# Mixer rows of layer 0 finished by tile inside the aggregation instead of in the output stage

**Trace summary.** One profiled execution on the slowest core, in us unless ns is written; L12 is line 12 of the kernel. 1 busy time (PEld: TensorE's weight loads), 2 busy tenths in 40 slices (PEclk: granted clock), 3 DMA queues, 4 the chain that ended last, 5 costly groups with the idle time before them and its releaser, 6 DMA issues. The chain is left out here.

```text
span 6405.1 us, 92725 instructions
## 1 busy us (share of the span) xinstructions
PE 4831.9 (75%) x22052; PEld 3567.0 (56%) x22053; DVE 4615.7 (72%) x8912; ACT 1909.4 (30%) x5438; POOL 3970.2 (62%) x4128
## 2 busy tenths in 40 slices
PE   1667667667666764699867767768778887999999
PEld 1445555555555553499535444445555556566666
DVE  8988787888887878633667666666676667776666
ACT  8322223333322322444410000012222215343333
POOL 0017777777777776155157777777777765555554
PEclk7778888888888887799978888887777778999999
DMA  2022222222222222322555555555555543000001
GB/s 61 21 48 58 56 57 57 57 57 57 57 57 57 57 57 66 120 71 70 159 140 144 139 138 139 141 143 148 147 147 144 145 136 94 5 5 5 10 5 40
DMA packets 383490, 530.81 MB, mean 83 GB/s; under 512 B 123365, under 2 KB 244290, under 8 KB 383362
## 3 DMA queue, kind: packets, MB, share of 16 engines
q0 software_dynamic: 139360, 299.13, 19.6%
q1 hardware_dynamic: 244002, 230.23, 12.2%
HBM read 472.51 MB, written 56.57 MB: 83 GB/s over the span
## 5 line engine op out<-in xcount | busy, mean ns | idle before, releaser
L892 POOL DMA_INDIRECT got<-table,st_idx x3232 | 3079.7, 953 | 1011.2 <-issue 902.2
L970 PE MATMUL ps_sum<-weighted,hot 128*128 128x260 f32 x6464 | 1854.7, 445 | 196.3 <-DVE acc L1042 192.5
L970 PEld LDWEIGHTS ps_sum<-weighted,hot 128*128 128x128 f32 x6464 | 1389.4, 226 | 610.0 <-DVE acc L1042 276.8
L1042 DVE TENSOR_TENSOR acc<-acc,ps_sum 128x260 f32 x1664 | 706.8, 425 | 736.0 <-PE ps_sum L970 585.3
L955 PE MATMUL ps_score<-score_split,hot_t 128*128 x3232 | 243.8, 185 | 942.2 <-DVE z L1022 916.8
L1034 DVE TENSOR_TENSOR weighted<-got,ps_weight 128x2048 f32<-128x2048 f32 x404 | 921.5, 2281 | 5.8 <-ACT weighted L930 0.8
L927 ACT ACTIVATE ps_weight<-z 128x32 f32<-128x32 f32 x404 | 81.2, 201 | 2644.5 <-DVE z L1022 2644.5
L955 PEld LDWEIGHTS ps_score<-score_split,hot_t 128*128 128x128 bf16 x3232 | 191.5, 100 | 1121.3 <-issue 1105.2
L993 DVE TENSOR_TENSOR hot<-ps_score,row_loc 128x1024 f32<-128x1024 f32 x404 | 491.9, 1218 | 3.4
L3134 PE MATMUL ps_yf<-ws_f,h2t 128*128 128x256 f32 x1568 | 348.8, 380 | 2.1 <-ACT h2t L3191 1.7
L3134 PEld LDWEIGHTS ps_yf<-ws_f,h2t 128*128 128x128 f32 x1568 | 297.2, 190 | 62.8 <-issue 18.9
(11 more groups left out here) (585 smaller groups left out, 8788.1 us busy)
## 6 DMA issues: line engine op xcount, KB each, us to landing
spread<-row_list SPq DMA_DIRECT2D x404, 256.0 KB
got<-table,st_idx POOLq DMA_INDIRECT x3232, 3.0
gate_xin<-ball_rows SPq DMA_DIRECT2D x98, 128.0 KB
got_y_e<-y_rows SPq DMA_DIRECT2D x10, 896.0 KB
table<-row_e SPq DMA_DIRECT2D x50, 130.0 KB, 3.0
ball_rows<-xt SPq DMA_DIRECT2D x10, 640.0 KB, 5.4
mix_xin<-ball_rows SPq DMA_DIRECT2D x49, 128.0 KB
xn_rows<-xs_m SPq DMA_DIRECT2D x49, 128.0 KB, 1.7
```

The lines of the kernel that those rows point to most:

```text
L892: pool.indirect_dma_start(got[:, r, k, :], None, table, bass.IndirectOffsetOnAxis(ap=st_idx[:, r, k:k + 1], axis=0))\
L970: last = nc.tensor.matmul(ps_g[:, p % 2, 0:AW], hot[:, r % 2, k, :], weighted[:, r % 2, k, :], start=(k == n * p), stop=(k == n * p + n - 1))
L1042: nc.vector.tensor_tensor(acc[:, ds(b * AW, AW)], acc[:, ds(b * AW, AW)], ps_g[:, p % 2, 0:AW], ALU.add).then_inc(added, 1)
```

**Old kernel.**

| what | us |
|---|---|
| median of 3 runs | 6399.69 (6396.32 to 6412.14) |
| the profiled execution: its time, its span | 6406.94, 6405.1 |
| sums added into `acc` by layer 0 (L1042), first | 474.7 |
| output stage on VectorE, first instruction (L1671) | 2502.81 |
| output stage, first addition into `x_res` (L1652) | 2557.34 |
| routing stage on VectorE, first instruction (L1803) | 2625.85 |
| VectorE busy, 1400 to 2400 us | 803.39 |
| ScalarE busy, 1400 to 2400 us | 298.20 |
| GpSimd busy, 1400 to 2400 us | 758.03 |

**Task.**

```python
def proj(x, c):                      # c = 1
    maxnorm = (1.0 - BALL_EPS) / jnp.sqrt(c)
    n = _norm(x)
    return jnp.where(n > maxnorm, x / n * maxnorm, x)
def expmap0(u, c):
    n = _norm(u)
    return jnp.tanh(sc * n) * u / (sc * n)
...
    fx_h = proj(expmap0(out, c), c)
    ft = jnp.transpose(logmap0(proj(fx_h, c), c), (1, 2, 0))
    ft = conv1d(ft, w_res, pad=0) + b_res[None, :, None]
    fx = proj(expmap0(jnp.transpose(ft, (2, 0, 1)), c), c)
...
xn = _layernorm(x, axis=-1)
x = x + _L0_gnn_ref(xn, ...) + _L0_mix_ref(xn[None], ...)[0]
x = x + _L0_ffn_ref(_layernorm(x, axis=-1)[None], ...)[0]   # gate logits, top 2 of 8 experts
```

**Change tried.**

`BallMix` now finishes a tile of the mixer's rows: in the turn after the linear map, the scale is taken from `s3` by a logarithm and an exponential, and applied with the bias as the rows leave PSUM; two steps later the squares of the tile are summed, and from them come the norm, its inverse and the tanh; a turn later the tile is multiplied by the factor and x is added, from a row tile that a DMA loaded. The output stage does this for the last tile alone, adds `acc` to `x_res` with no GpSimd work, does the normalization by the denominators within the tile loop, and keeps all gate logits in one PSUM bank, which one instruction reads at the end.

```diff
 # BallMix.load
+        if r == 3 and self.has(turn - 2):
+            if self.later_than(turn, 3):
+                sp.wait_ge(self.moved, turn - 2)
+            whole = self.x[0:(NT - 1) * P, :].rearrange("(t p) d -> t p d", p=P)
+            sp.dma_start(self.x_rows[:, :], whole[ds(turn - 2, 1), :, :].rearrange("o p d -> (o p) d")).then_inc(self.rows_in, 16)
 # BallMix.scalar
+        if r == 1 and self.has(t - 2):
+            act.wait_ge(self.g_kept, t - 1)
...
+            nc.scalar.activation(self.junk_x[:, :], self.g.x[:, ds(t - 2, 1), :]..., ACT.Square,
+                                 accum_out=self.mix.s4[:, :]).then_inc(self.s4_ready, 1)
...
+        if r == 3 and self.has(t - 1):
+            act.wait_ge(self.f3_ready, t)
...
+            nc.scalar.activation(self.ln3[:, :], self.f3[:, :], ACT.Ln).then_inc(self.logged3, 1)
+        if r == 3 and self.has(t - 2):
+            act.wait_ge(self.f4_ready, t - 1)
...
+            nc.scalar.activation(self.ln4[:, :], self.f4[:, :], ACT.Ln).then_inc(self.logged4, 1)
+        if r == 3 and self.has(t):
             act.wait_ge(self.logged, t + 1)
             nc.scalar.activation(self.eps[:, :], self.lnf[:, :], ACT.Exp, bias=self.log_eps[:, 0:1], scale=-0.5).then_inc(self.eps_ready, 1)
+        if r == 3 and self.has(t - 1):
+            act.wait_ge(self.logged3, t)
+            nc.scalar.activation(self.root3[:, :], self.ln3[:, :], ACT.Exp, bias=self.log_lim[:, 0:1], scale=-0.5).then_inc(self.root3_ready, 1)
+        if r == 3 and self.has(t - 2):
+            act.wait_ge(self.logged4, t - 1)
+            nc.scalar.activation(self.n4[:, :], self.ln4[:, :], ACT.Exp, scale=0.5).then_inc(self.n4_ready, 1)
+            nc.scalar.activation(self.inv4[:, :], self.ln4[:, :], ACT.Exp, scale=-0.5).then_inc(self.inv4_ready, 1)
+            act.wait_ge(self.n4_ready, t - 1)
+            nc.scalar.activation(self.th4[:, :], self.n4[:, :], ACT.Tanh).then_inc(self.th4_ready, 1)
 # BallMix.vector_first
+        if r == 0 and self.has(t - 3):
+            dve.wait_ge(self.th4_ready, t - 2)
+            dve.wait_ge(self.inv4_ready, t - 2)
+            nc.vector.scalar_tensor_tensor(self.factor4[:, :], self.th4[:, :], LIM, self.inv4[:, :], ALU.min, ALU.mult).then_inc(self.factor4_ready, 1)
+            dve.wait_ge(self.rows_in, t * 16 - 32)
+            dve.wait_ge(self.factor4_ready, t - 2)
+            part = self.g.x[:, ds(t - 3, 1), :].rearrange("p t d -> p (t d)")
+            nc.vector.scalar_tensor_tensor(part, part, self.factor4[:, 0:1], self.x_rows[:, :], ALU.mult, ALU.add).then_inc(self.moved, 1)
         if r == 0 and self.has(t - 2):
             dve.wait_ge(self.g_made, t - 1)
-            nc.vector.tensor_copy(self.g.x[:, ds(t - 2, 1), :]..., self.banks[:, 2, 0:D]).then_inc(self.g_kept, 1)
+            dve.wait_ge(self.root3_ready, t - 1)
+            nc.vector.scalar_tensor_tensor(self.g.x[:, ds(t - 2, 1), :]..., self.banks[:, 2, 0:D], self.root3[:, 0:1],
+                                           self.mix.br[:, :], ALU.mult, ALU.add).then_inc(self.g_kept, 1)
+        if r == 3 and self.has(t - 1):
+            dve.wait_ge(self.s3_ready, t)
...
+            nc.vector.tensor_scalar(self.f3[:, :], self.s3[:, :], ATANH_LIM ** 2, None, ALU.max).then_inc(self.f3_ready, 1)
+        if r == 3 and self.has(t - 2):
+            dve.wait_ge(self.s4_ready, t - 1)
...
+            nc.vector.tensor_scalar(self.f4[:, :], self.mix.s4[:, :], 1e-30, None, ALU.max).then_inc(self.f4_ready, 1)
 # stage_l0_out
-                for s in range(SUPS):
-                    a, b = s * SUP, min((s + 1) * SUP, NT - 1)
-                    sp.dma_start(x2[:, a:b, :], x[a * P:b * P, :].rearrange("(t p) d -> p t d", p=P)).then_inc(back[s], 16)
...
-                for t in range(NT):
...
-                    nc.gpsimd.tensor_tensor(a3[:, t, 0:D], a3[:, t, 0:D], x2[:, t, :], ALU.add).then_inc(joined, 1)
...
-                for t in range(NT):
-                    act.wait_ge(ft_ready, t + 1)
...
-                    nc.scalar.activation(junk[:, :], g.x[:, t, :], ACT.Square, accum_out=s4[:, t:t + 1]).then_inc(sq, 1)
...
-                            last = nc.tensor.matmul(ps_r[:, t % 2, 0:GATE_W], st[:, t % 2, c * P:(c + 1) * P], wl[:, c, :], start=(c == 0), stop=(c == 1))
+                            last = nc.tensor.matmul(ps_r[:, t * 8:t * 8 + GATE_W], st[:, t % 2, c * P:(c + 1) * P], wl[:, c, :], start=(c == 0), stop=(c == 1))
...
 # renew
-                        dve.wait_ge(joined, t + 1)
-                        nc.vector.scalar_tensor_tensor(g.x[:, t, :], g.x[:, t, :], s3[:, t:t + 1], a3[:, t, 0:D], ALU.mult, ALU.add).then_inc(x_new, 1)
+                        if t % SUP == 0:
+                            tell(t // SUP)
+                        dve.wait_ge(told, t // SUP + 1)
+                        if t == NT - 1:
+                            dve.wait_ge(last_moved, 1)
+                        nc.vector.tensor_tensor(g.x[:, t, :], g.x[:, t, :], a3[:, t, 0:D], ALU.add).then_inc(x_new, 1)
...
-                for t in range(NT):
-                    nc.vector.scalar_tensor_tensor(g.x[:, t, :], g.x[:, t, :], s3[:, t:t + 1], br[:, :], ALU.mult, ALU.add).then_inc(ft_ready, 1)
-                    if t % SUP == SUP - 1 and t < 4 * SUP:
-                        tell(t // SUP)
...
-                    if i >= 3:
-                        t = i - 3
-                        dve.wait_ge(rowed, t + 1)
-                        nc.vector.tensor_tensor(comb[:, t * 8:(t + 1) * 8], ps_r[:, t % 2, 0:8], bias[:, :], ALU.add).then_inc(row_ready, 1)
...
+                dve.wait_ge(rowed, NT)
+                nc.vector.tensor_tensor(comb[:, 0:NT * 8]..., ps_r[:, 0:NT * 8]..., bias[:, :].unsqueeze(1).to_broadcast([P, NT, 8]), ALU.add)
```

More of the change, by code:

```diff
@@ L1236, with __init__ @@
     TILES_ = NT
-    spans = ((1, 2, "second"), (2, NT - 1, "tiles"), (NT - 1, NT, "tiles"), (NT, NT + 1, "drain"))
+    spans = ((1, 2, "second"), (2, 3, "third"), (3, NT - 1, "tiles"), (NT - 1, NT, "tiles"), (NT, NT + 1, "drain"))
     M = 6
     CH = 3 * P
-    def __init__(self, nc, g, mix):
-        self.nc, self.g, self.mix = nc, g, mix
+    def __init__(self, nc, g, mix, x):
+        self.nc, self.g, self.mix, self.x = nc, g, mix, x
     def enter(self, own):
@@ L1267, in enter @@
         self.log_eps = sb("mix_log_eps", [P, 1])
+        self.log_lim = sb("mix_log_lim", [P, 1])
+        self.x_rows = sb("mix_x_rows", [P, D])
+        self.junk_x = sb("mix_junk_x", [P, D], BF16)
+        self.s3, self.f3, self.ln3, self.root3 = (sb(name, [P, 1]) for name in ("mix_s3c", "mix_f3", "mix_ln3", "mix_root3"))
+        self.f4, self.ln4, self.n4, self.inv4, self.th4, self.factor4 = (
+            sb(name, [P, 1]) for name in ("mix_f4", "mix_ln4", "mix_n4", "mix_inv4", "mix_th4", "mix_factor4"))
         self.banks = own.enter_context(nc.psum_tensor("ps_mix", [P, 3, 512], F32))
@@ L1275, in enter @@
         self.chain, self.logged, self.based = sem("mix_chain"), sem("mix_logged"), sem("mix_based")
+        self.f3_ready, self.logged3, self.root3_ready = sem("mix_f3_ready"), sem("mix_logged3"), sem("mix_root3_ready")
+        self.s4_ready, self.f4_ready, self.logged4, self.n4_ready = (
+            sem("mix_s4_ready"), sem("mix_f4_ready"), sem("mix_logged4"), sem("mix_n4_ready"))
+        self.inv4_ready, self.th4_ready, self.factor4_ready, self.moved, self.rows_in = (
+            sem("mix_inv4_ready"), sem("mix_th4_ready"), sem("mix_factor4_ready"), sem("mix_moved"), sem("mix_x_rows_in"))
     def has(self, t):
@@ L1286, in prepare @@
         self.nc.vector.memset(self.log_eps[:, :], math.log(1e-15)).then_inc(self.based, 1)
+        self.nc.vector.memset(self.log_lim[:, :], math.log(ATANH_LIM)).then_inc(self.based, 1)
     def load(self, sp, turn, r):
@@ L1380, in scalar @@
                 keep(j)
+        if r == 1 and self.has(t - 2):
+            act.wait_ge(self.g_kept, t - 1)
+            if self.later_than(t, 3):
+                act.wait_ge(self.f4_ready, t - 2)
+            nc.scalar.activation(self.junk_x[:, :], self.g.x[:, ds(t - 2, 1), :].rearrange("p t d -> p (t d)"), ACT.Square,
+                                 accum_out=self.mix.s4[:, :]).then_inc(self.s4_ready, 1)
         if r == 2 and self.has(t):
@@ L1385, in scalar @@
             if self.later_than(t, 2):
-                act.wait_ge(self.s3_ready, t - 1)
+                act.wait_ge(self.f3_ready, t - 1)
             nc.scalar.activation(self.junk_o[:, :], self.o[:, :, :].rearrange("p g e -> p (g e)"), ACT.Square,
-                                 accum_out=self.mix.s3[:, ds(t - 1, 1)]).then_inc(self.s3_ready, 1)
+                                 accum_out=self.s3[:, :]).then_inc(self.s3_ready, 1)
             act.wait_ge(self.o_turned, t)
@@ L1400, in scalar @@
             nc.scalar.activation(self.lnf[:, :], self.f2[:, :], ACT.Ln).then_inc(self.logged, 1)
+        if r == 3 and self.has(t - 1):
+            act.wait_ge(self.f3_ready, t)
+            if self.later_than(t, 2):
```

(88 more changed lines are left out.)

**After the run.** The edit saved 0.76% of the run time.

The changed kernel takes 6354.84 us in the median of 4 runs (6345.53 to 6359.30), against 6400.23 us in 4 runs of the kernel before: ratio 0.9924, 95% interval 0.9907 to 0.9941, 45.4 us less.

The account below looks back on a forecast made before the run. It took GpSimd's gather to bound the aggregation and VectorE the output stage's tile loop. 49 - 4 - 2 = 43 us gained, taken as 41 for unseen waits, gave 6359 us, between 6349 and 6382.

Parts of the forecast that it names:

- The work before the first addition into `x_res` falls away but for one normalization: Output stage of layer 0: path from the denominators' reciprocals to the first addition goes, except one normalization of 2.02 us; 49 us gained.
- those 49 us: Output stage: the stretch from 2505.5 us, end of the reciprocals, to the first addition at 2557.34 us, less one normalization.
- GpSimd's contention: Output stage's tile loop: VectorE loses the slowdown from GpSimd working beside it, about 4 us saved.
- The tile loop becomes 4 us dearer: Output stage: evictions (7 us) and contention (4) go; six normalizations (12), last tile's chain (2), later eviction (0.5) come.
- The evictions of the logits: Output stage's tile loop: VectorE loses 49 small evictions, about 7 us saved; one later eviction costs 0.5 us.
- The last tile's own chain: Output stage: finishing the last tile there was to cost VectorE 2 us.
- The turns of the aggregation cost nothing, the last one 2 us: Layer 0's aggregation: 1.5 to 2.5 us added per turn fits VectorE's 3.4 us wait; only the last turn costs 2 us.
- the way to the other side: Aggregation: ScalarE's chain holds VectorE beyond its slack, 1.2 us a turn, 58 us over 48 turns: 6417 us; slower given 0.04.

**Why the prediction was right.**

The time fell because the output stage of layer 0 shrank from 123.0 to 74.2 us, while the aggregation that took over the work grew by 3.5 us: 48.8 - 3.5 = 45.3 us, and 45.4 us was measured. Two things made the stage shorter: the pass over all tiles (scaling, squares, tanh) left it, and so did GpSimd's addition of x. With x alone put back on GpSimd the stage took 103.0 us, so in this order the pass and the smaller edits are 20 us of the gain and GpSimd is 28.8.

- *The work before the first addition into `x_res` falls away but for one normalization: 49 us.* Right: this stretch went from 51.8 to 2.1 us, 49.7 us less. With the scaling alone moved into the aggregation, 14 us of it went, and the kernel took 16.3 us less than before.
- *What those 49 us are.* The prediction read them as a pass of VectorE and ScalarE, and put GpSimd's contention at about 4 us, in the tile loop. There the size was off. With GpSimd adding zeros beside the changed output stage, so that nothing had to land, 20.5 us of the gain were lost. In the kernel before GpSimd worked beside the pass as well: the scaling kept VectorE busy for 653 ns a tile on average and 409 ns before GpSimd began, 49 x 0.244 = 12 us of the 49. The sum came out because it counted the whole stretch, and the change takes away both, the pass and what stretched it; had x stayed on GpSimd, the same reading would have promised nearly as much, and only some 20 us were measured. The shares depend on the order: VectorE's wait of 9.8 us for the first x lay hidden under the pass and shows only without it. The kernel before with x alone taken off GpSimd was not run, so what GpSimd cost beside the whole pass stays open.
- *The tile loop becomes 4 us dearer.* 1.8 us, but by terms that were off and made up for one another. The evictions of the logits were worth 2 to 3.4 us of the output stage when put back alone, not 7. The additions of the loop kept VectorE busy for 18.7 us instead of 25.1, and the small operations of the variances for about 2 us less; some 5 us of this are GpSimd's, close to the 4, and some 3 are the plainer addition, which the sum left out. The last tile's own chain cost nothing that shows: it ran while VectorE would have waited for a root (the wait there fell from 1.7 to 0.9 us).
- *The turns of the aggregation cost nothing, the last one 2 us.* Nearly: 2.9 us over the gathers and 0.5 us after the last. Without the guest's new work the gathers took 7.4 us less than with it, and 4.6 less than in the kernel before, in one execution each. The claim on which this rests, that the gather sets the pace and VectorE's waits for rows are free, is shown by adding five operations of VectorE to a turn: 6.3 us more of work made the turn 2.6 us longer and turned VectorE's wait for rows into the gather's wait for VectorE.
- *ScalarE's chain could hold VectorE at the head of a turn (the way to the other side).* It didn't: in the changed kernel VectorE's only new wait there is 0.2 us a turn, for its own factor.

**What to carry to other kernels.**

Work that stands alone between two stages is nearly free where another engine sets the pace, as far as the engine that takes it up waits for that pace: read that wait per turn (here 3.4 us), and expect the room to end there or little beyond (here about 4.6 us: the change used about 1, and 3.6 more were free). When GpSimd is taken out of a stage, price what it did to VectorE's two-input operations beside it, not only its own path: compare what one and the same operation costs before and after GpSimd starts.

**What the runs showed of the hardware.**

- An operation of VectorE over 128x49, which takes 0.19 us alone, took 4.93 us and ended within 0.04 us of the end of a run of 28 additions on GpSimd. That reads as if it did not get in between two of them; it was seen in one execution.
- GpSimd's first instruction after the gathers that was no memset started about 8 us late, an addition or an index pattern (IOTA) alike. In the changed kernel, whose output stage gives GpSimd only memsets, the delay turned up in the routing stage, which began at 2579.7 us; nothing waited for it there, for VectorE reads that tile only at 2597.3 us. In the kernel before, whose GpSimd had been adding x, the same operation started with the stage. Timelines of GpSimd, after and before:

```profile
2587.82 0.23 POOL L1803 IOTA slot_tile_no<- 8x105 f32 x1 [81.64 <-issue]
```

```profile
2625.83 0.23 POOL L1764 IOTA slot_tile_no<- 8x105 f32 x1 [55.74 <-POOLq L98]
```

  The Trainium skill, page "GPSIMD Engine Reference", section "Instruction dispatch", states about 6 us for the first call to a freshly loaded kernel; the 8.05 us here, with memsets running at once before it, point the same way and are longer. The trace has two MODIFY_POOL_CONFIG instructions of GpSimd's sequencer where each delay begins (at 2506.8 us where GpSimd adds zeros, at 2579.7 us in the changed kernel), and none at the IOTA of the kernel before. That code was being loaded in these 8 us was not shown.
